# Attention's closing normalization and the second network's node stage, written as one stage by groups

**Trace summary.** The page is one execution under the profiler, slowest core; times in us unless marked ns, Lnnn a source line. Parts: engine busy times, 40 slices in busy tenths (PEclk is TensorE's granted clock), DMA queues, the critical chain, the costliest instruction groups (busy, mean ns, idle before and its releaser), DMA issues. The chain is left out here.

```text
span 4304.5 us, 72325 instructions
## 1 busy us (share of the span) xinstructions
PE 3391.7 (79%) x19215; PEld 2337.3 (54%) x19215; DVE 2784.6 (65%) x6280; ACT 1755.0 (41%) x3306; POOL 2343.1 (54%) x1862
## 2 busy tenths in 40 slices
PE   2889898963388777699986999779996785777765
PEld 1555565543155555377763777547774343555542
DVE  7566565524477656688866898678886216666643
ACT  2778787732355444334323334333332111222223
POOL 2677777763777770155552555525554004777740
PEclk9999999965688888799997999879998787999997
DMA  9533333431599987399985999769996204555550
GB/s 383 181 79 72 83 72 79 72 21 33 122 225 221 206 176 196 105 228 231 233 151 127 231 231 232 126 160 230 227 225 134 43 17 129 158 158 157 158 89 30
DMA packets 1185080, 648.99 MB, mean 151 GB/s; under 512 B 964771, under 2 KB 1142990, under 8 KB 1181326
## 3 DMA queue, kind: packets, MB, share of 16 engines
q1 hardware_dynamic: 1020094, 516.41, 48.7%
q0 software_dynamic: 164816, 130.66, 18.3%
HBM read 370.95 MB, written 112.07 MB: 112 GB/s over the span
## 5 line engine op out<-in xcount | busy, mean ns | idle before, releaser
L1170 POOL DMA_INDIRECT sums<-l_total,l_place x450 | 741.4, 1648 | 708.1 <-issue 371.3
L1053 PE MATMUL ps<-Thi 128*128 128x400 f16 x1600 | 568.3, 355 | 214.1 <-DVE l_L L1210 183.1
L1072 PE MATMUL ps<-Hhi,l_PThi 128*128 128x256 f16 x2500 | 685.0, 274 | 6.2 <-DMA l_PTlo<-l_elo 6.2
L1072 PE MATMUL ps<-Hlo,l_PThi 128*128 128x256 f16 x2500 | 684.9, 274 | 0.0
L1072 PE MATMUL ps<-Hhi,l_PTlo 128*128 128x256 f16 x2500 | 684.8, 274 | 0.0
L291 POOL DMA_INDIRECT counts<-times,cell x280 | 486.8, 1739 | 158.5 <-issue 74.3
L1053 PE MATMUL ps<-Tlo,Thi 128*128 128x400 f16 x1600 | 567.7, 355 | 0.0
L1053 PE MATMUL ps<-Thi,Tlo 128*128 128x400 f16 x1600 | 564.8, 353 | 0.0
L407 POOL DMA_INDIRECT rows<-in_x_blocks,rec x440 | 423.2, 962 | 229.4 <-issue 116.1
L1603 POOL DMA_INDIRECT h_rows<-rows,h_sd x440 | 419.5, 954 | 214.3 <-issue 123.8
L525 PE MATMUL ps<-prod,oh 128*128 128x512 f32 x880 | 503.2, 655 | 31.5 <-ACT prod L470 20.1
(11 more groups left out here) (242 smaller groups left out, 5900.4 us busy)
## 6 DMA issues: line engine op xcount, KB each, us to landing
l_L<-counts SPq DMA_DIRECT2D x100, 1600.0 KB
counts<-zeros SPq DMA_DIRECT2D x25, 1600.0 KB, 9.5
counts<-l_L SPq DMA_DIRECT2D x25, 1600.0 KB, 5.9
l_ids<-in_ids SPq DMA_DIRECT2D x75, 384.0 KB
h_attr<-in_attr SPq DMA_DIRECT2D x220, 128.0 KB
l_attr<-in_attr SPq DMA_DIRECT2D x75, 192.0 KB
sums<-l_total,l_place POOLq DMA_INDIRECT x450
rows<-in_x_blocks,rec POOLq DMA_INDIRECT x440
```

The costliest lines, as they stand in the source:

```text
L1053: last = nc.tensor.matmul(ps[:, c % 4, 0:SC], T[a][:, t, q], T[b][:, t, cols], start=(t, a, b) == (0, 0, 0), stop=(t, a) == (1, 1))
L1072: last = nc.tensor.matmul(ps[:, 6 + k, 0:D], PT[a][:, k, t, :], HS[b][:, t, :], start=(t, a, b) == (0, 0, 0), stop=(t, a) == (W - 1, 1))
L1170: pool.indirect_dma_start(out=self.io["sums"], out_offset=bass.IndirectOffsetOnAxis(ap=place[:, k, q:q + 1], axis=0), in_=total[:, k, q, : ...
```

**Old kernel.**

| | us |
|---|---|
| median of 3 runs | 4286.01 (4281.87 to 4286.86) |
| the profiled execution, its own time | 4306.29 |
| its span in the trace | 4304.5 |
| busy: PE, DVE, ACT, POOL | 3391.7, 2784.6, 1755.0, 2343.1 |
| granted TensorE clock, mean (1 is full speed) | 0.887 |

**Computes.**

```python
def _layernorm(x, axis=-1, eps=1e-05):
    m = jnp.mean(x, axis=axis, keepdims=True)
    v = jnp.var(x, axis=axis, keepdims=True)
    return (x - m) / jnp.sqrt(v + eps)
...
    # layer 2
    sums = segment_sum(edge_attr, src, num_segments=n)           # [n, 64]
    counts = segment_sum(ones, src, num_segments=n)
    edge_attr_agg = sums / jnp.maximum(counts, 1.0)[:, None]
    u_expanded = u[batch]                                        # batch is all zeros
    combined = jnp.concatenate([x, edge_attr_agg, u_expanded], axis=1)
    h = jax.nn.relu(combined @ W1 + b1)                          # 448 -> 512
    return h @ W2 + b2                                           # 512 -> 256
...
    x = _layernorm(x + _L0_gnn_ref(...))
    x = _layernorm(x + _L1_gnn_ref(...))   # attention, four rounds
    x = _layernorm(x + _L2_gnn_ref(...))
    x = _layernorm(x + _L3_gnn_ref(...))
```

**Modification.** add_norm is gone as a stage, and layer2_nodes does its work by groups. GpSimd adds attention's input to X and, later, b2 to X (into Y), so that the one-row matmul falls away and VectorE adds Y to the product. VectorE makes the statistics of a group, ScalarE its square root, VectorE writes X, for group g + 1 while TensorE has group g; TensorE's transposes of group g + 1 stand ahead of the outputs of group g, and read X with no copy. The closing normalization goes by groups too, one group behind. The tables have a buffer for each window, so that no load of them waits. All is written out, with no loop of the chip.

```diff
@@ -1348,44 +1348,21 @@
                 nc.vector.tensor_tensor(by_table(away), every(dump), by_table(home), ALU.subtract)
-    def add_norm(self):
...
     def layer2_nodes(self):
         nc, io, ps = self.nc, self.io, self.ps
         C = MUL + 1
         KH = HID // P
-        loaded, u_ready, bias_sum, bias_ready = (self.sem("g_" + x) for x in ("loaded", "u", "bsum", "bias"))
-        tab_in, mean_ready, turned, moved = (self.sem("g_" + x) for x in ("tab", "mean", "turned", "moved"))
-        hid_ready, hid_moved, o_ready, resid, chain, consts, staged = (self.sem("g_" + x) for x in (
-            "hid", "hmoved", "o", "resid", "chain", "consts", "staged"))
+        kept_in = [self.sem(f"g_kept_in{g}") for g in range(len(GROUPS))]
+        tab_in = [self.sem(f"g_tab_in{g}") for g in range(len(GROUPS))]
+        first_in, loaded, w2_in, b2_in, bias_sum, bias_ready = (self.sem("g_" + x) for x in (
+            "first", "loaded", "w2", "b2", "bsum", "bias"))
+        added, in_stats, in_var, in_std, in_inv, x_ready = (self.sem("g_" + x) for x in (
+            "added", "istats", "ivar", "istd", "iinv", "xready"))
+        mean_ready, turned, moved, hid_ready, hid_moved = (self.sem("g_" + x) for x in (
+            "mean", "turned", "moved", "hid", "hmoved"))
+        with_b2, o_ready, resid, out_stats, out_var, out_std, out_inv = (self.sem("g_" + x) for x in (
+            "withb2", "o", "resid", "ostats", "ovar", "ostd", "oinv"))
+        chain, consts = self.sem("g_chain"), self.sem("g_consts")
         with ExitStack() as ctx:
             sb = lambda name, shape, dt=F32: self.sb(ctx, name, shape, dt)
             W1x = sb("W1x", [P, 2, HID])
@@ -1395,148 +1372,246 @@
             ucol = sb("ucol", [P, 1])
             b1 = sb("b1", [P, KH])
             bias = sb("bias", [P, KH])
-            b2 = sb("b2", [1, D])
-            ones = sb("g_ones", [1, P])
-            tabs = sb("tabs", [P, 4, TABLES, C])
+            b2 = sb("b2", [P, D])
+            epsc = sb("g_eps", [P, 1])
+            tabs = sb("tabs", [P, W, TABLES, C])
             pair = sb("g_pair", [P, 4, 3, C])
             summ = sb("g_sum", [P, 4, C])
             inv = sb("g_inv", [P, 4])
             mean = sb("g_mean", [P, 4, P])
-            stage = sb("g_stage", [P, 4, D])
             xT = sb("xT", [P, 3, 4 * P])
             hid = sb("g_hidT", [P, KH, 4 * P])
             Y = sb("Yg", [P, W, D])
-            scalar_part, vector_begin, vector_part, _ = self.norm_end(ctx, "gn", Y)
+            st, mv, std = sb("g_st", [P, 2, W, 6]), sb("g_mv", [P, 2, W, 2]), sb("g_std", [P, 2, W])
             sums = io["sums"].rearrange("(t r) c -> t r c", t=TABLES)
             block = ctx.enter_context(nc.Block())
-
...
+            last_group = len(GROUPS) - 1
             @block.sync
             def _(sp):
+                def kept(g):
+                    w, m = GROUPS[g]
+                    sp.dma_start(Y[:, w:w + m, :], io["x_kept"][w * P:(w + m) * P, :]
+                                 .rearrange("(w p) d -> p w d", p=P)).then_inc(kept_in[g], 16)
+                def tables(g):
+                    w, m = GROUPS[g]
+                    for x in range(w, w + m):
+                        sp.dma_start(tabs[:, x, :, :], sums[:, x * P:(x + 1) * P, :]
+                                     .rearrange("t p c -> p t c")).then_inc(tab_in[g], 16)
+                kept(0)
+                kept(1)
+                sp.dma_start(W1u[:], io["W1"][D + MUL:D + MUL + P, :]).then_inc(first_in, 16)
+                sp.dma_start(ucol[:], io["u"][0:1, :].rearrange("o p -> p o"),
+                             allow_slow_non_contiguous=True).then_inc(first_in, 16)
+                sp.dma_start(b1[:], io["b1"]).then_inc(first_in, 16)
+                tables(0)
                 sp.dma_start(W1x[:], io["W1"][0:D, :].rearrange("(t p) n -> p t n", p=P)).then_inc(loaded, 16)
                 sp.dma_start(W1a[:], io["W1"][D:D + MUL, :]).then_inc(loaded, 16)
-                sp.dma_start(W1u[:], io["W1"][D + MUL:D + MUL + P, :]).then_inc(loaded, 16)
...
+                sp.dma_start(b2[:], io["b2"].to_broadcast([P, D])).then_inc(b2_in, 16)
+                sp.dma_start(W2[:], io["W2"].rearrange("(t p) n -> p t n", p=P)).then_inc(w2_in, 16)
+                for g in range(1, len(GROUPS)):
+                    if g > 1:
+                        kept(g)
+                    tables(g)
             @block.gpsimd
             def _(pool):
-                def body(i, m):
-                    wait_pos(pool, turned, 3 * i)
-                    nc.gpsimd.tensor_copy(stage[:, 0:m, :], self.X[:, bass.ds(i * 4, m), :]).then_inc(staged, 1)
-                loop(pool, body)
+                def add_kept(g):
+                    w, m = GROUPS[g]
+                    pool.wait_ge(kept_in[g], 16)
+                    nc.gpsimd.tensor_tensor(self.X[:, w:w + m, :], self.X[:, w:w + m, :], Y[:, w:w + m, :],
+                                            ALU.add).then_inc(added, 1)
+                def add_b2(g):
+                    w, m = GROUPS[g]
+                    pool.wait_ge(x_ready, g + 1)
+                    nc.gpsimd.tensor_tensor(Y[:, w:w + m, :], self.X[:, w:w + m, :],
+                                            b2[:].unsqueeze(1).to_broadcast([P, m, D]),
+                                            ALU.add).then_inc(with_b2, 1)
+                add_kept(0)
+                add_kept(1)
+                pool.wait_ge(b2_in, 16)
+                for g in range(len(GROUPS)):
+                    add_b2(g)
+                    if g + 2 < len(GROUPS):
+                        add_kept(g + 2)
             @block.vector
             def _(dve):
-                vector_begin(dve)
...
+                nc.vector.memset(epsc[:], 1.0e-5).then_inc(consts, 1)
+                nc.vector.memset(mean[:], 0.0).then_inc(consts, 1)
+                dve.wait_ge(consts, 2)
+                t = Tally(chain, 0)
+                def statistics(side, g, source, stats_ready, var_ready):
+                    w, m = GROUPS[g]
+                    for x in range(w, w + m):
+                        last = nc.vector.bn_stats(st[:, side, x, :], source[:, x, :])
+                    last.then_inc(stats_ready, 1)
+                    dve.wait_ge(stats_ready, g + 1)
+                    for x in range(w, w + m):
+                        last = nc.vector.bn_aggr(mv[:, side, x, :], st[:, side, x, :])
+                    last.then_inc(var_ready, 1)
+                def apply(side, g, source, std_ready, inv_ready):
+                    w, m = GROUPS[g]
+                    dve.wait_ge(std_ready, g + 1)
+                    nc.vector.reciprocal(std[:, side, w:w + m], std[:, side, w:w + m]).then_inc(inv_ready, 1)
+                    dve.wait_ge(inv_ready, g + 1)
+                    for x in range(w, w + m):
+                        last = nc.vector.tensor_scalar(self.X[:, x, :], source[:, x, :], mv[:, side, x, 0:1],
+                                                       std[:, side, x:x + 1], ALU.subtract, ALU.mult)
+                    return last
+                def enter(g):
+                    dve.wait_ge(added, g + 1)
+                    statistics(0, g, self.X, in_stats, in_var)
+                def entered(g):
+                    apply(0, g, self.X, in_std, in_inv).then_inc(x_ready, 1)
+                def means(g):
+                    w, m = GROUPS[g]
+                    dve.wait_ge(tab_in[g], 16 * m)
+                    tab = tabs[:, w:w + m]
+                    t.link(dve, nc.vector.tensor_tensor(pair[:, 0:m], tab[:, :, 0:3, :], tab[:, :, 3:6, :], ALU.add))
                     t.link(dve, nc.vector.tensor_tensor(summ[:, 0:m], pair[:, 0:m, 0, :], pair[:, 0:m, 1, :],
                                                         ALU.add))
                     t.link(dve, nc.vector.tensor_tensor(summ[:, 0:m], summ[:, 0:m], pair[:, 0:m, 2, :], ALU.add))
                     t.link(dve, nc.vector.tensor_scalar(inv[:, 0:m], summ[:, 0:m, MUL], 1.0, None, ALU.max))
                     t.link(dve, nc.vector.reciprocal(inv[:, 0:m], inv[:, 0:m]))
-                    wait_pos(dve, moved, 3 * i)
-                    for w in range(m):
-                        last = nc.vector.tensor_scalar(mean[:, w, 0:MUL], summ[:, w, 0:MUL], inv[:, w:w + 1], None,
+                    wait_pos(dve, turned, 3 * g)
+                    for x in range(m):
+                        last = nc.vector.tensor_scalar(mean[:, x, 0:MUL], summ[:, x, 0:MUL], inv[:, x:x + 1], None,
                                                        ALU.mult)
                     last.then_inc(mean_ready, 1)
-                def body(i, m):
...
+                def residuals(g):
+                    w, m = GROUPS[g]
+                    dve.wait_ge(with_b2, g + 1)
+                    for x in range(w, w + m):
+                        dve.wait_ge(o_ready, x + 1)
+                        nc.vector.tensor_tensor(Y[:, x, :], ps[:, 5 + x % 2, 0:D], Y[:, x, :],
```

(141 more changed lines are left out.)

**Effect.** The kernel now needs 2.8% less time.

The changed kernel takes 4166.77 us (median of 4 runs, 4158.55 to 4174.05) against 4286.43 us of the kernel before: 0.9721 of its time, 95% interval 0.9703 to 0.9739.

The account below looks back on a forecast made before the run. The prediction took one dependent chain, not an engine, to bound the kernel where the change acts. Savings of 48 + 25 + 24 = 97 us, all on the path, gave 4286 - 97 = 4189 us, range 4170 to 4222.

Parts of the forecast that it names:

- the terms of its sum: Savings in the two stages: 48 us in five periods, 25 ahead of them (29 less 4), 24 at the end; 97 together.
- That a dependent chain, and no engine, bound the two stages: Two stages, 266 us: TensorE waits for means, transposes and relus in each group, and its clock falls after such waits.
- The new period of 21 us: A group of four windows: 21 us instead of 30.6, some 1 us above TensorE's floor; five periods save 48 us.
- The floor worked out from the rows: TensorE's full-clock work in a group of four windows: 22.6 us, of which the b2 matmuls are 2.5.
- the stretch of 105 us that the forecast used: Middle of the two stages before: TensorE busy for 88.1 of 105 us at clock 0.88, the basis for 22.6 us.
- The front: 29 us saved up to the first means: Start to first means: 19 us instead of 48, as only four windows' input and tables and one group's norm remain.
- 4 us given back in the first group, to a cold TensorE and the next group's transposes: Ahead of the five periods: 4 us lost again out of the 29 saved up to the first means.
- The end: 24 us saved: After the last full group: of 35.5 us, about 12 remain for the one-window group and its own norm.
- The way to the other side, GpSimd's adds at 21 us each: GpSimd's two adds per group: would set a 42 us period, a 280 us stage and 4300 us; slower put at 0.02.

**Why the prediction was right in kind and 23 us short.**

The main cause of the gain is that each engine's work for a group is issued one group ahead of TensorE, so that TensorE no longer waits. Over five full groups it was busy for 99.54 of 99.90 us at a granted clock of 1.00, where before it had 131.3 of 153.4 us at 0.90. With the lead alone taken away and all else of the change kept, the kernel took 4241.8 instead of 4166.8 us, and its stage 230.0 us instead of 146.9 (266.4 before, in two stages). A group's time fell from 30.6 to 20.0 us: 3.3 us of that are b2's matmuls, by the run with them put back alone; 4.4 us are the waits; and the 2.9 us left over are put down to the clock, by subtraction. Beside this stands a second cause that does not need the lead: the first means end 35 us earlier, in the run without the lead too.

The step of the prediction that failed is the size of the terms of its sum, not the mechanism. All four came out better than put, most of all the first group's stretch, charged with 4 us where it gained 3.8, and the way to the first means, put at 19 us where it took 12.8.

Point by point:

- *That a dependent chain, and no engine, bound the two stages.* Right. Before, a group of four windows took 30.6 us, with waits of 2.9 us for the means, 0.7 for the transposed copy and 0.9 for the last relu. Behind the wait of 2.9 us TensorE ran at the lower of its two clock levels, 1.2 GHz: the same two matmul records took 2.07 us instead of 1.02. The Trainium skill, TensorE: Matmul & The Clock Gate, section HAM oscillation, tells of waits between bursts of matmuls after which each next burst starts cold; this trace agrees, for a wait of 2.94 us.
- *The new period of 21 us.* Mis-sized by a margin of 1 us. The floor worked out from the rows, 22.6 us of TensorE's work on a group at the full clock less 2.5 for b2's matmuls, 20.1, was the period itself: 20.0 us. That made five groups worth 53 us and not 48. That the floor hit so well is luck: b2's matmuls were worth 3.3 us a group and not 2.5 (with them put back alone the period was 23.3 us), and the work of a group was not 22.6 but about 23.6 (131.3 us at 0.90 over five whole groups; the stretch of 105 us that the forecast used held no whole number of groups). The two misses cancel. With b2 put back the time rose by only 7.8 us; the start of the stage scatters by 32 us between the traces, so b2's price rests on the trace alone.
- *The front: 29 us saved up to the first means.* Measured 35. The step put the time to that point at 19 us; it took 12.8. The first group's tables came in 9.7 us after the start, behind two groups' input, one weight and two small loads, and the first norm's statistics were done by then. With the norm done for all windows ahead of TensorE, that point came 45.4 us after the start, about 33 without the writes that GpSimd held up in that run alone; so the norm by groups is some 20 of the 35 us, an estimate, and what parts the other 15 was not shown.
- *4 us given back in the first group, to a cold TensorE and the next group's transposes.* Wrong in sign: this stretch gained 3.8 us. The next group's transposes did take 1.4 us, and the write and transposes of X, which now follow the means, 3.3 more. But the first group, too, lost its b2 matmuls, 3.3 us. And the cold was there before as well: the first group's hidden matmuls ran at the lower clock for 9 us (pairs of records of 1.8 to 2.1 us). In the trace after, the pairs take 1.02 to 1.13 us from the first one on, which was luck in part: in a second trace of the same kernel, behind the same transposes and the same wait of 0.76 us, the first three pairs took 2.05, 1.91 and 1.36 us, and the stretch gained 1.8 us.
- *The end: 24 us saved.* Measured 27. The one-window group, its norm and what was left of the sixth group's norm take 8.3 us after the last full group, not about 12.
- *The way to the other side, GpSimd's adds at 21 us each.* For four windows they take 2.3 to 2.5 us. The forecast was about right to price them at some two copies of 1.04 us.

All four terms were taken with caution in the same direction, and their misses (6, 8, 5 and 3 us) add up to 22 of the 23 us; the lower end of the range, 19 us under the forecast, did not hold that sum.

Two rivals of the cause were tried. The kernel before with its loop over groups written out had a stage of 264.3 us and a period of 30.5, so the chip's loop is 2 us of the gain. And with the norms done for all windows at once but the groups still one ahead, the stage took 197.3 us and the time 4207.0: 50 us more of stage, some 12 of them the writes that GpSimd held up, so that the norm by groups is worth about 38 us, an estimate. Without the lead the norm stood between TensorE's groups, and the period was 34.0 us, longer than before; the front and the end still gained 35 and 16 us, and the stage was 36 us shorter than before. Norms for all windows and no lead at once were not run, nor the joined stage or the earlier loads alone. The costs of undoing the parts in the stage (83, 50 and, for b2, 23 us) add up to more than the gain of 119.5, so they are not shares of it.

**What to carry to other kernels.**

Where a stage's engines take turns, add up the slowest engine's work at its full clock, over whole groups: here, with everything else of a group issued one group ahead and fitting in that time, that work was the new period, 20.0 us, with nothing on top. A serial pass over all data ahead of or behind such a stage gains at the ends when it goes into the groups, but pays in full only if they run ahead: without the lead it made each group 3.4 us longer than before. When all the terms of a sum are taken cautiously, widen the range on the side that this caution leaves out.

**What the runs showed of the hardware.**

GpSimd's add kept VectorE's writes of X waiting. In the changed kernel four writes (L1467) that take 1.38 us alone took 5.49 us while the two adds ran from 3344.49 to 3349.22 us, and one small operation on 128 x 4 elements took 2.20 us instead of 0.17:

```profile
3317.38 2.20 DVE L1486 TENSOR_SCALAR g_inv<-g_sum 128x4 f32<-128x4 f32 x1
...
3343.02 1.38 DVE L1467 TENSOR_SCALAR X<-X,g_mv,g_std 128x256 f32<-128x256 f32 x4
...
3344.53 5.49 DVE L1467 TENSOR_SCALAR X<-Yg,g_mv,g_std 128x256 f32<-128x256 f32 x4
3350.87 0.42 DVE L1499 TENSOR_TENSOR Yg<-ps,Yg 128x256 f32<-128x256 f32 x1 [0.85 <-PE ps L1562]
```

The small one ended at 3319.58 us, the add beside it (2.46 us from 3317.10) at 3319.56. GpSimd's adds hardly got longer (2.34 to 2.46 us beside VectorE's writes, 2.34 while VectorE stood idle), and statistics of four windows took 1.41 us beside them as elsewhere. The Trainium skill, SBUF — State Buffer, section SBUF: two separate sides, says that the port pair that VectorE and GpSimd share is "an exclusive lock, not a bandwidth split"; these rows agree for the writes. It cost nothing in the changed kernel, and some 12 us with the norms done for all windows ahead of TensorE. But the last row shows how little was left: VectorE was done 0.85 us before TensorE's first output of the group.

With the transposes put back behind the outputs, TensorE's clock took no harm from waits of 0.81 and 0.84 us in a group; behind waits of 2.94 us (the kernel before) and 8.55 us (no lead) it was at half. And it is not the same in every execution of one kernel: behind the same 12 transposes and the same wait of 0.76 us, the first group's first two hidden records took 1.10 us in one trace of the changed kernel and 2.05 us in another.
